# Second pass with x and v loaded in pairs of tiles, the norm's shift folded downstream, and a wide channel mean

**Profiler page.** How to read it: one execution, slowest core, us unless ns; L and a number is a source line. 1 busy time by engine, 2 the same in 40 slices (tenths; PEclk the granted TensorE clock), 3 DMA queues, 4 the chain that set the end, 5 groups by cost and what they waited for, 6 DMA issues and landing times.

```text
span 1823.2 us, 35077 instructions; the slowest of 8 cores (1788.0 to 1823.2 us)
## 1 busy us (share of the span) xinstructions
PE 1495.0 (82%) x14225; PEld 822.1 (45%) x14225; DVE 1472.1 (81%) x1507; ACT 1337.2 (73%) x1882; POOL 1147.5 (63%) x533
## 2 busy tenths in 40 slices
PE   0279999989899999898899999998588888576655
PEld 0244445445445544454455444544455555342222
DVE  5839978798897898898978978989559988957664
ACT  0037968789798797797897977979578987645552
POOL 2017967678797797787877967979147776703221
PEclk9569878899999999999999999999799998868887
DMA  9921110101102101112011011000499999679996
GB/s 305 328 59 38 40 58 24 47 31 52 59 24 59 47 24 59 41 42 59 24 59 47 36 47 49 34 24 24 118 235 256 265 257 239 164 145 230 230 230 146
DMA packets 159685, 194.03 MB, mean 106 GB/s; under 512 B 9628, under 2 KB 117260, under 8 KB 156196
## 3 DMA queue, kind: packets, MB, share of 16 engines
q1 hardware_dynamic: 156644, 186.98, 38.9%
q0 software_dynamic: 2880, 4.80, 0.9%
HBM read 140.62 MB, written 51.12 MB: 105 GB/s over the span
## 4 chain that ended last, share of the span: by engine, by line
DVE 31%; ACT 21%; PE 21%; DMA 9%; issue 9%; SPq 4%; POOL 4%; ACTq 0%; POOLq 0%; DVEq 0%
DVE ps L1388 14%; PE ps L1037 11%; ACT arena L755 8%; DMA arena<-in_x 5%; POOL arena L652 3%; ACT arena L730 3%; DVE arena L1368 3%; SPq L549 2%; PE ps L1296 2%; DMA arena<-x_scratch 2%; ACT arena L779 2%; DVE arena L1503 2%; DVE arena L1499 2%; ACT ps L740 2%; DVE arena L1487 2%
## 5 line engine op out<-in xcount | busy, mean ns | idle before, releaser
L652 POOL TENSOR_TENSOR arena<-arena 128x1024 f32<-128x1024 f32 (+1 forms) x384 | 901.8, 2352 | 257.4 <-ACT arena L755 215.1
L1388 DVE SCALAR_TENSOR_TENSOR ps<-arena,dw,ps 128x1024 f32<-128x1024 f32 (+1 forms) x672 | 821.1, 1274 | 164.7 <-ACT ps L740 161.1
L1037 PE MATMUL ps<-arena 128*128 128x512 f32 x1728 | 838.5, 628 | 0.7 <-ACT arena L730 0.5
L1037 PEld LDWEIGHTS ps<-arena 128*128 128x128 f32 x1728 | 325.5, 200 | 335.8 <-issue 327.6
L755 ACT ACTIVATE arena<-arena,dw 128x1024 f32<-128x1024 f32 (+1 forms) x432 | 473.7, 1143 | 0.9 <-POOL arena L652 0.9
L730 ACT ACTIVATE arena<-ps,bias_u 128x512 f32<-128x512 f32 x288 | 197.0, 684 | 153.2 <-PE ps L1037 152.7
L1296 PE MATMUL ps<-arena 128*26 128x128 f32 (+1 forms) x1536 | 124.4, 484 | 58.9 <-ACT arena L950 57.2
L441 POOL DMA_DIRECT2D out<-arena x60 | 40.1, 677 | 186.0 <-DVE arena L1637 186.0
L1049 PEld LDWEIGHTS ps<-ident,arena 128*128 128x128 f32 x762 | 93.6, 144 | 138.3 <-issue 64.0
L1049 PE MATMUL ps<-ident,arena 128*128 128x128 f32 x762 | 120.3, 283 | 30.1 <-DVE arena L1368 19.3
L673 POOL TENSOR_TENSOR arena<-arena 128x1024 f32<-128x1024 f32 x32 | 78.1, 2441 | 99.0 <-ACT arena L884 70.9
(11 more groups left out here) (169 smaller groups left out, 1580.5 us busy)
## 6 DMA issues: line engine op xcount, KB each, us to landing
arena<-x_scratch SPq DMA_DIRECT2D x170, 192.0 KB, 6.6
arena<-in_x SPq DMA_DIRECT2D x24, 1024.0 KB, 11.3
arena<-in_x SPq DMA_DIRECT2D x16, 1536.0 KB, 9.5
arena<-in_x SPq DMA_DIRECT2D x32, 768.0 KB, 7.9
arena<-v_scratch SPq DMA_DIRECT2D x32, 768.0 KB, 8.0
v_scratch<-arena SPq DMA_DIRECT2D x45, 512.0 KB, 2.9
x_scratch<-arena SPq DMA_DIRECT2D x32, 256.0 KB, 4.3
out<-arena SPq DMA_DIRECT2D x68, 78.0 KB
```

What stands on the lines that cost most here:

```text
L652: nc.gpsimd.tensor_tensor(acc, acc if z > 1 else part(e - 1), part(e), ALU.add).then_inc(pool_step, 1)
L1037: ins = mm(ps[:, 4 + t % 2, :], wc[:, k, P * m:P * (m + 1)], xin[:, odd, k, TILE * j:TILE * (j + 1)], start=(k == 0), stop=(k == G - 1))
L1388: V.scalar_tensor_tensor(out=dst if last else acc, in0=ubuf[:, m, r0 + dy:r1 + dy, dx:dx + W], scalar=dw[:, m, 3 * dy + dx:3 * dy + dx + 1 ...
```

**Old kernel.**

| | before |
|---|---|
| time, median of 3 runs | 1824.29 us (1821.22 to 1824.31) |
| profiled execution, its own time | 1825.09 us |
| its span (slowest of 8 cores) | 1823.2 us (cores 1788.0 to 1823.2) |
| PE busy | 1495.0 us (82%) |
| DVE busy | 1472.1 us (81%) |
| ACT busy | 1337.2 us (73%) |
| POOL busy | 1147.5 us (63%) |
| DMA | 194.03 MB, mean 106 GB/s |

**Reference program.**

```python
# layer 0
x = x + L0(_gn(x))        # L0: channel norm, three 1x1 convolutions, 3x3 depthwise convolutions,
                          #     channel attention out = softmax(q k^T) v, then:
return _layernorm_c(out, ln2_w, ln2_b)
# _layernorm_c(x, w, b): (x - mu) / sqrt(var + eps) * w + b, mu and var over the 384 channels of a pixel
# layer 1
x = x + L1(_gn(x))        # L1: mean and maximum of each channel make a gate, the gate makes a 7x7
                          #     depthwise kernel, and this is convolved with _gn(x)
```

**Modification.** x and v come in transfers of two tiles (runs of 1024 pixels); three pairs of x and two of v are held instead of four and three single tiles. The norm's shift ln2_b is no longer added to x by ScalarE: the scratch holds the sum without it, and maximum, channel mean, the convolution's pad value and its constant take it in afterwards. The channel mean of a tile is made by four matmuls of 512 columns into four partition quarters of one bank, and spread by one matmul with a matrix of ones, instead of sixteen and four matmuls of 128 columns. VectorE's scaling reads the spread reciprocal from PSUM instead of ScalarE's copy.

```diff
@@ -74,6 +74,8 @@
 QUAD = 32
 
 T2 = HW // TILE
+DUO = 2
+DUOS = T2 // DUO
 
 PAIR = 2 * HEAD
 PAIRS = C // PAIR
@@ -81,7 +83,7 @@
 
 GRAM_QK, GRAM_QQ = 0, G * PAIR
 assert GRAM_QQ + len(OWN) * QUAD <= 512
-V_SLOTS, X_SLOTS, O_SLOTS, O_BANKS = 3, 4, 3, 5
+V_PAIRS, X_PAIRS, O_SLOTS, O_BANKS = 2, 3, 3, 5
 ROW_BANK, MEAN_BANK, DEV_BANK = 5, 6, 7
 
 K7 = 7
@@ -242,9 +244,10 @@
         assert o <= o_ubuf
 
         o = o_acc
-        vin, o = carve(o, V_SLOTS, PAIRS, TILE)
-        assert NB % 2 == 0 and o <= o_acc + 2 * G * PX
-        x2, _ = carve(0, X_SLOTS, G, TILE)
+        vin, o = carve(o, V_PAIRS, PAIRS, DUO * TILE)
+        assert NB % 2 == 0 and (o - o_acc) // V_PAIRS <= 2 * G * PX
+        x2, o_x2_end = carve(0, X_PAIRS, G, DUO * TILE)
+        assert o_x2_end <= o_ubuf
         ow, o = carve(o, O_SLOTS, G, TILE)
         osq, o = carve(o, 2, G, TILE)
         bn2, o = carve(o, G, T2, 6)
@@ -260,7 +263,7 @@
 
 
         og, o = carve(0, 2, WINDOWS, STORE_UNITS * QC, W)
-        assert o >= o_ysq
+        o = max(o, o_x2_end)
         xw0, o = carve(o, UC, WINDOWS, XS)
         wT, o = carve(o, 2, G, C)
         wmx, o = carve(o, G, K7 * K7)
@@ -278,7 +281,7 @@
         assert o_spread_end <= o_qkT
         at, o = carve(o_spread_end, G * P)
         at_mean, o = carve(o, PAIRS, QUAD)
-        mean_row, o = carve(o, 2, W)
+        mean_row, o = carve(o, 2, TILE)
         mean_o, o = carve(o, 2, TILE)
         dev_o, o = carve(o, 2, TILE)
         assert o <= ARENA
@@ -355,8 +358,8 @@
         pair_summed = sem("pair_summed")
         at_mean_ready = sem("at_mean_ready")
 
-        x2_in = [sem(f"x2_in{i}") for i in range(X_SLOTS)]
-        v2_in = [sem(f"v2_in{i}") for i in range(V_SLOTS)]
+        x2_in = [sem(f"x2_in{i}") for i in range(X_PAIRS)]
+        v2_in = [sem(f"v2_in{i}") for i in range(V_PAIRS)]
         omean_ready = sem("omean_ready")
         omean_copied = sem("omean_copied")
         omean_spread = sem("omean_spread")
@@ -372,10 +375,9 @@
         o_weighted = sem("o_weighted")
         dev_copied = sem("dev_copied")
         pool_scaled = sem("pool_scaled")
-        x_biased = sem("x_biased")
         x1_ready = sem("x1_ready")
         bn_done = sem("bn_done")
-        x1_stored = [sem(f"x1_stored{i}") for i in range(X_SLOTS)]
+        x1_stored = [sem(f"x1_stored{i}") for i in range(X_PAIRS)]
         batch_done = sem("batch_done")
 
         l1_in = sem("l1_in")
@@ -463,6 +465,15 @@
         def rows_turned_by(i, k):
             return [r for r in range(rows_of(i)[0], RB) if (6 * r + 5) // 4 == k]
 
+        def px_of(T):
+            return slice(TILE * (T % DUO), TILE * (T % DUO + 1))
+
+        def x2_tile(T):
+            return x2[:, T // DUO % X_PAIRS, :, px_of(T)]
+
+        def vin_tile(T, k):
+            return vin[0:PAIR, T // DUO % V_PAIRS, k, px_of(T)]
+
         pooled = (l1v[:, 0], l1v[:, 1])
         gxv = l1v[:, 6]
 
@@ -519,17 +530,17 @@
             for g in range(G):
                 sp.dma_start(vr[:, g, HW - W:HW], tail[:, 3 * g + 2]).then_inc(tail_stored, 16)
 
-            def load_x2(T):
-                sp.dma_start(x2[:, T % X_SLOTS], xr[:, :, T * TILE:(T + 1) * TILE]).then_inc(x2_in[T % X_SLOTS], 16)
-
-            def load_v2(T):
-                sp.dma_start(vin[0:PAIR, T % V_SLOTS], v_pairs[:, :, T * TILE:(T + 1) * TILE]
-                             ).then_inc(v2_in[T % V_SLOTS], 16)
+            def load_x2(e):
+                sp.dma_start(x2[:, e % X_PAIRS], xr[:, :, e * DUO * TILE:(e + 1) * DUO * TILE]).then_inc(x2_in[e % X_PAIRS], 16)
+
+            def load_v2(e):
+                sp.dma_start(vin[0:PAIR, e % V_PAIRS], v_pairs[:, :, e * DUO * TILE:(e + 1) * DUO * TILE]
+                             ).then_inc(v2_in[e % V_PAIRS], 16)
 
 
             sp.wait_ge(u_ready, NB * U_TILES)
-            for T in range(X_SLOTS):
-                load_x2(T)
+            for e in range(X_PAIRS):
+                load_x2(e)
 
             sp.wait_ge(turned, (NB - 1) * TURNS)
             sp.wait_ge(squared, (NB - 1) * len(SQUARED))
@@ -537,8 +548,11 @@
             for g in range(G):
                 sp.wait_ge(v_stored[g], 16 * NB)
             sp.wait_ge(tail_stored, 16 * G)
-            for T in range(V_SLOTS):
-                load_v2(T)
+            load_v2(0)
+            sp.wait_ge(turned, NB * TURNS)
+            sp.wait_ge(squared, NB * len(SQUARED))
+            for e in range(1, V_PAIRS):
+                load_v2(e)
             for dst, src in ((wT[:, 0], w_avg), (wT[:, 1], w_max), (wmx, w_mix_ch), (betam, betam_in), (wmk, wmk_in),
                              (delta, delta_in), (spreadf, spread_in)):
                 sp.dma_start(dst, src).then_inc(l1_in, 16)
@@ -552,34 +566,34 @@
 
 
             for T in range(T2 + 3):
-                if T + V_SLOTS < T2:
+                if T % DUO == DUO - 1 and T // DUO + V_PAIRS < DUOS:
 
                     sp.wait_ge(omean_ready, T + 1)
                     sp.wait_ge(o_ready, G * (T + 1))
-                    load_v2(T + V_SLOTS)
+                    load_v2(T // DUO + V_PAIRS)
                 stored = T - 2
                 if 0 <= stored < T2:
-                    s = stored % X_SLOTS
+                    s = stored // DUO % X_PAIRS
                     sp.wait_ge(x1_ready, stored + 1)
                     for g in range(LG):
                         held = min(P, CL - P * g)
                         sp.dma_start(x1_dram[PAD + ROWS_T * stored:PAD + ROWS_T * (stored + 1), P * g:P * g + held].rearrange("y p w -> p y w"),
-                                     x2[0:held, s, g].rearrange("p (y w) -> p y w", w=W)).then_inc(x1_stored[s], 16)
+                                     x2_tile(stored)[0:held, g].rearrange("p (y w) -> p y w", w=W)).then_inc(x1_stored[s], 16)
                 done = T - 3
-                if done >= 0 and done + X_SLOTS < T2:
-
-                    sp.wait_ge(bn_done, done + 1)
-                    sp.wait_ge(x1_stored[done % X_SLOTS], 16 * LG * (done // X_SLOTS + 1))
-                    load_x2(done + X_SLOTS)
+                if done >= 0 and done % DUO == DUO - 1:
+
+                    e = done // DUO
+                    sp.wait_ge(x1_stored[e % X_PAIRS], 16 * LG * DUO * (e // X_PAIRS + 1))
+                    if e + X_PAIRS < DUOS:
+                        sp.wait_ge(bn_done, done + 1)
+                        load_x2(e + X_PAIRS)
 
                     for v in range(1, NY):
-                        if done == (OUT_Y * v + WIN_Y - PAD - 1) // ROWS_T:
+                        if e == (OUT_Y * v + WIN_Y - PAD - 1) // ROWS_T // DUO:
                             for u in range(UNITS_AHEAD):
                                 load_windows(u, v)
 
             sp.wait_ge(batch_done, 1)
-            for s in range(X_SLOTS):
-                sp.wait_ge(x1_stored[s], 16 * LG * T2 // X_SLOTS)
 
             for v in range(1, NY):
                 load_windows(1, v)
@@ -664,9 +678,9 @@
 
 
             for T in range(T2):
-                px = x2[:, T % X_SLOTS]
-
-                pool.wait_ge(x_biased, T + 1)
+                px = x2_tile(T)
+
+                pool.wait_ge(x2_in[T // DUO % X_PAIRS], 16 * (T // DUO // X_PAIRS + 1))
                 pool.wait_ge(dev_copied, T + 1)
                 pool.wait_ge(o_weighted, T + 1)
                 po = ow[:, T % O_SLOTS, 1:G]
@@ -856,7 +870,7 @@
 
             def copy_mean(T):
                 act.wait_ge(omean_ready, T + 1)
-                A(mean_row[:, T % 2], ps[:, ROW_BANK, 0:W], ACT.Copy).then_inc(omean_copied, 1)
+                A(mean_row[:, T % 2], ps[:, MEAN_BANK, :], ACT.Copy).then_inc(omean_copied, 1)
 
             def copy_mean_spread(T):
                 act.wait_ge(omean_spread, T + 1)
@@ -879,17 +893,8 @@
             def copy_dev(T):
                 act.wait_ge(obc_ready, T + 1)
                 if T > 1:
-                    act.wait_ge(o_scaled, T - 1)
                     act.wait_ge(pool_scaled, T - 1)
                 A(dev_o[:, T % 2], ps[:, DEV_BANK, :], ACT.Copy).then_inc(dev_copied, 1)
-
-            def bias_x(T):
-
-                act.wait_ge(x2_in[T % X_SLOTS], 16 * (T // X_SLOTS + 1))
-                for a in range(G):
-                    px = x2[:, T % X_SLOTS, a]
-                    ins = A(px, px, ACT.Identity, bias=par["ln2_b"][:, a:a + 1])
-                ins.then_inc(x_biased, 1)
 
             copy_mean(0)
             copy_mean_spread(0)
@@ -901,9 +906,8 @@
                 if T + 1 < T2:
                     copy_mean_spread(T + 1)
                 act.wait_ge(ostat_ready, T + 1)
-                A(std2[:, T % 2], ps[:, ROW_BANK, W:2 * W], ACT.Sqrt, bias=eps_gn[:, 0:1]).then_inc(ostd_ready, 1)
+                A(std2[:, T % 2], ps[:, ROW_BANK, 0:W], ACT.Sqrt, bias=eps_gn[:, 0:1]).then_inc(ostd_ready, 1)
                 weigh_o(T)
-                bias_x(T)
                 if T + 1 < T2:
                     square_o(T + 1, range(G - 1))
                 if T + 2 < T2:
@@ -1162,16 +1166,12 @@
 
```

(52 more changed lines are left out.)

**Effect.** The edit cost 1.1% of the run time.

| | before | after |
|---|---|---|
| time, median (lowest to highest) | 1822.76 us (1820.61 to 1824.31) | 1844.72 us (1837.64 to 1857.73) |
| ratio, 95% interval | 1 | 1.0108 (1.0074 to 1.0142) |
| span of the slowest core | 1823.2 us | 1844.5 us |
| DVE busy | 1472.1 us | 1450.4 us |
| ACT busy | 1337.2 us | 1292.9 us |

The medians are of all runs and the ratios leave out those in which the cores of one die took longer at a lower clock, here the one of 1857.73 us.

What follows compares the result with a forecast made beforehand. The prediction took VectorE as the second pass's limit, with DMA just keeping up. 19 us from the shorter tile plus 5 from ScalarE, against 2 at the start, gave 22 us saved: 1802 us, range 1785 to 1823.

Steps and rivals of the forecast that it cites:

- keep up narrowly: Second pass: DMA, at 263 GB/s when full, was expected to carry the shorter tile, since x and v runs are twice as long.
- 2 us on it: Start of the second pass: six tiles of x queued ahead of v were put at a loss of 2 us.
- The scaling on VectorE: Second pass: the product with the spread reciprocal, reading PSUM, falls from 1.44 to about 0.65 us, 0.79 saved per tile.
- the sum: Second pass: VectorE's tile 6.6 us, 6.8 with hand-overs; 0.6 x 32 = 19 us, plus 5, against 2, gives 22 us saved.
- The tile of 6.8 us: Second pass: VectorE 6.6 us and TensorE 6.57 per tile, with hand-overs 6.8 us, saving 19 us over 32 tiles.
- The rival: Second pass: v pairs land late, TensorE waits some 3 us for each of 14, tile unshortened, about 1850 us; slower 0.13.
- The longer runs: Loads of x and v: runs twice as long should help DMA keep up; longer first loads gave 328 GB/s against 263.
- ScalarE's wait for x: Second pass: without the bias instructions (1.95 us) ScalarE loses its wait for x, 9.43 us once; counted as 5 us saved.

**Why the prediction was wrong.**

The prediction had 1802 us, 22 us faster; the kernel took 1844.72 us, 1.1% slower than before.

**The main cause: SP's queue waits for a store to land before it loads.** The step that failed is the one that let DMA "keep up narrowly": it counted bytes and rates, and did not follow what the queue waits for between its transfers. The queue is one program in order. After the change it loads a pair of x only when the stores of the pair that it overwrites have landed, and the last of these is issued directly behind the loads of a pair of x and a pair of v. The store lands some 15 us after its issue (15.42 and 15.25 us in two rounds of the chain), and the next load of v stands behind that wait. One such round carries two tiles; over the pass a tile takes 7.73 us in the median of the cores. On the slowest core the queue stood still 63.7 us in 13 such waits, and before the change 5.2 us in 4. With this wait and the load of x behind it moved one tile later, and nothing else, the tile takes 6.81 us and the steady part, from the first to the last tile's maximum, 211.1 us instead of 239.6. Before the change it was 237.5 us. So the other parts of the change were worth 26 us there, and the wait took 28. With the wait moved the kernel took 1800.23 us (ratio to before 0.9878, 0.9833 to 0.9924); in the profiled execution some cores' first pass ended earlier than before, which this edit does not touch, and the second pass by itself is some 15 us shorter than before, by the medians of its three stretches (13.0 us more at the start, then 1.8 and 26.3 less).

**The second cause: v comes late at the start.** Three pairs of x are issued ahead of the first pair of v. From the first load of x to the first channel mean it took 21.5 us before and 35.8 after, so 14 us; the prediction had put 2 us on it. With one pair of x ahead of v the stretch is 18.7 us. On the slowest core the start costs 14.2 us and the steady part 9.4, which with two small terms of -0.6 and -1.5 gives the 21 us by which the span grew. In the median of the cores the start costs 14.3 us and the steady part only 2.1: against the kernel before most of the loss is the start, against the forecast most of it is the store wait.

**The scaling on VectorE: right in kind, a little too large in size.** It was to fall from 1.44 to 0.65 us by reading its second operand from PSUM. It fell to 0.73. With the store wait moved, putting the operand back in SBUF cost 0.56 us per tile (7.37 against 6.81), where the sum had 0.6. With both inputs in SBUF the same instruction took from 752 to 2703 ns in the kernel before, 1436 in the median; with one in PSUM it took 726 to 749 ns. In the kernel before it took 0.75 us where GpSimd's product began 0.1 us after it, and 2.35 us where GpSimd's had begun 0.6 us ahead of it. The Trainium skill's page "GPSIMD Engine Reference", section "1. Specifications", says that GpSimd shares its SBUF interfaces with VectorE and contends with VectorE instructions that have two SBUF inputs. The runs agree with it.

**The tile of 6.8 us: right, but not in this kernel.** VectorE's and TensorE's work does allow it; the kernel with the later wait showed 6.81. That it comes so near is partly luck: the sum took 6.6 us for VectorE alone, and the kernel that loads single tiles and half of v showed 6.49. What holds the tile at 6.81 with the wait moved is not shown.

**The rival: near in time, for another reason.** The prediction's strongest way to a slower kernel was that a pair of v lands only after both older tiles are used, so that TensorE waits some 3 us for each of 14 later pairs on an unshortened tile, and the time is about 1850 us. It was given a chance of 0.13. TensorE did wait for v 12 times on the slowest core, 62.1 us, of which 25.2 at the start; (62.1 - 25.2) / 11 = 3.4 us for each later wait. But the two pairs of v were not the reason: with the same two pairs and only the store wait and the load of x moved, the later waits for v came to 5.6 us in all (28.8 - 23.2). Nor does its sum give 1850: 14 waits of 3 us on an unshortened tile make 42 us, so 1866.

**The longer runs: not what matters.** The prediction leaned on them to lighten the transfers. With transfers of one tile, the same buffer space and the later wait, a tile took 6.85 us, and with pairs 6.81. The DMA share near 1 was read as a queue at its limit of 263 GB/s. It wasn't one: with pairs and the later wait the queue of core 5 moved 281 GB/s over 100 us.

**ScalarE's wait for x: gone, as forecast.** Between 1290 and 1620 us it was 13.2 us on the slowest core before, and none is seen after the change. The sum put 5 us on it; no run puts ScalarE's addition back alone, so what it is worth stays open.

Between 1400 and 1500 us on the slowest core the store of 256 KB landed 4.2 us after its issue in the median before the change and 11.8 us after it; in the rounds of the chain it was issued behind two loads of 1.5 MB each. The Trainium skill's page "DMA: Bandwidth & Descriptors", section "Queues, rings and completion order", says that each DMA engine takes the descriptors of one issuing queue in the order of its ring. The trace agrees with it.

**What to carry to other kernels.**

When transfers are made larger, follow the issuing queue as a program. In this kernel a store issued behind 3 MB of loads took some 15 us to land, and the loads that stood behind the wait for it in the program came late. Put the loads that the engines need next ahead of such a wait, and let the wait ask for a store that was issued a full step earlier: here the wait one tile later took the steady part from 239.6 to 211.1 us. A saving on the engine that sets the pace counts only if the supply can follow, so work out the issue order of the new version before adding up the engines.

**What the runs showed of the hardware that was not expected.**

A DMA share of 1 was no ceiling on the rate: from 1400 to 1500 us on core 5 the data queue carried 25.73 MB at 99.5% before and 27.33 MB at 106.7% with one-tile transfers, deeper rings and the store wait one tile later, and with pairs and the later wait DMA moved 281 GB/s at a share of 1.04. With the later wait in both, runs of 4 KB instead of 2 KB made the pass no faster (6.81 and 6.85 us per tile).
